# Score mask of a decoder kernel: two matmuls of 64 rows in place of two of 128 rows

## The edit

The mask is written by two matmuls that each use 64 rows of the array: the first bank from rows 0 to 63, the second from rows 64 to 127. The weights are no longer an identity but a 0/1 table `mask_rows` that picks, for each of the 128 output partitions, one of 64 mask rows: output partitions 0 to 31 take rows 32 to 63 of a half, all others the row of their place in their window. `mask_q` holds the same 64 rows in both halves. Number of matmuls, columns of each (512), type and banks stay as they were.

```diff
-        identb = sb("identb", [P, P], BF16)
+        mask_rows = sb("mask_rows", [P, P], BF16)
...
-            load(identb[:, :], a["identb"], s_const)
+            load(mask_rows[:, :], a["mask_rows"], s_const)
...
                 for par in range(2):
-                    mm(PS[par][:, :], identb[:, :], mask_q[:, :], start=True, stop=False, skip_group_check=True)
+                    rows = slice(64 * par, 64 * par + 64)
+                    mm(PS[par][:, :], mask_rows[rows, :], mask_q[rows, :], start=True, stop=False, skip_group_check=True)
...
-    mask_q = np.tile(np.concatenate([start, later], 1), (1, 4)).astype(bf)
+    mask_q = np.tile(np.concatenate([np.concatenate([win, win], 1), np.concatenate([start[0:WIN], win], 1)], 0), (2, 4)).astype(bf)
+    row, to = np.arange(P)[:, None] % 64, np.arange(P)[None, :]
+    mask_rows = (row == np.where(to < WIN, WIN + to, to % WIN)).astype(bf)
...
-        "ident": np.eye(P, dtype=np.float32), "identb": np.eye(P).astype(bf),
+        "ident": np.eye(P, dtype=np.float32), "mask_rows": mask_rows,
```

## The computation

```python
seq_p = jnp.pad(seq, ((1, 0), (0, 0)), constant_values=-1)
jt = jnp.concatenate([seq_p[:nw], seq_p[1:]], axis=1)
it = seq[:, :, None]
jb = jt[:, None, :]
mask = (it < jb) | (it > jb + w) | (jb == -1)
sim = jnp.einsum('bhwie,bhwje->bhwij', bq, bk2) * QK_SCALE
sim = jnp.where(mask, -jnp.finfo(sim.dtype).max, sim)
attn = jax.nn.softmax(sim, -1)
out = jnp.einsum('bhwij,bhwje->bhwie', attn, bv2)
```

## Where the time went without the edit

| | before |
|---|---|
| median of 3 runs | 948.35 us (945.67 to 950.31) |
| profiled execution, its own time | 947.93 us |
| its span | 946.1 us |
| mean granted TensorE clock | 0.981 |
| TensorE matmul busy | 886.1 us, 94% |
| VectorE busy | 760.8 us, 80% |
| ScalarE busy | 565.4 us, 60% |
| GpSimd busy | 470.5 us, 50% |
| chain that ended last: PE | 81% of the span |
| of it L784, the mask | 2% |

### One profiled run, no edit

How to read it: one execution, slowest core, us unless ns; L and a number is a source line. 1 busy time by engine, 2 the same in 40 slices (tenths; PEclk the granted TensorE clock), 3 DMA queues, 4 the chain that set the end, 5 groups by cost and what they waited for, 6 DMA issues and landing times.

```text
span 946.1 us, 36495 instructions
## 1 busy us (share of the span) xinstructions
PE 886.1 (94%) x15804; PEld 620.8 (66%) x15804; DVE 760.8 (80%) x1558; ACT 565.4 (60%) x1033; POOL 470.5 (50%) x440
## 2 busy tenths in 40 slices
PE   8776899999999999999999999999999999999985
PEld 5632467677666677776676767766667767767764
DVE  4465888898888898898798898898798898888542
ACT  3223557666656666765665765765666766765642
POOL 0146546636536636744735744753744653653400
PEclk9788999999999999999999999999999999999997
DMA  5101102201202201211210211210211210210100
GB/s 164 52 0 41 42 2 75 82 2 42 79 11 81 75 12 33 81 50 47 70 36 15 81 48 47 65 42 25 65 44 45 65 42 25 65 42 3 48 9 11
DMA packets 27327, 44.07 MB, mean 47 GB/s; under 512 B 4480, under 2 KB 15936, under 8 KB 27168
## 3 DMA queue, kind: packets, MB, share of 16 engines
q1 hardware_dynamic: 26480, 41.49, 15.5%
q10 hardware_dynamic: 688, 0.25, 0.1%
HBM read 18.84 MB, written 0.52 MB: 20 GB/s over the span
## 4 chain that ended last, share of the span: by engine, by line
PE 81%; issue 4%; DVE 4%; POOL 1%; ACT 1%; POOLq 0%; DVEq 0%
PE front L768 24%; PE front L775 9%; PE back L850 9%; PE weighed L826 8%; PE scores L795 7%; PE back L878 6%; PE front L807 5%; PE back L837 4%; PE back L930 3%; PE scores L784 2%; PE back L857 2%; PE back L871 1%; PE back L863 1%; POOL rope L1336 1%; DVE rope_b L1148 1%
## 5 line engine op out<-in xcount | busy, mean ns | idle before, releaser
L1328 POOL TENSOR_TENSOR rope<-rope,rope_b 128x512 f32<-128x512 f32 x192 | 242.4, 1273 | 160.8 <-DVE rope_b L1148 160.8
L768 PE MATMUL front<-wqkv,xk 128*128 128x512 f32 x576 | 298.1, 615 | 9.9 <-DVE rope_b L1148 8.3
L1336 POOL TENSOR_TENSOR rope<-rope,rnorm 128x512 f32<-128x512 f32 x192 | 196.4, 1045 | 44.9 <-DVE rnorm L1171 44.9
L995 ACT ACTIVATE sq<-front 128x512 f32<-128x512 f32 x192 | 114.9, 598 | 121.1 <-PE front L768 118.6
L1012 ACT COPY qk_t<-front 128x512 f32<-128x512 f32 x192 | 111.2, 592 | 97.4 <-PE front L775 97.4
L1144 DVE TENSOR_TENSOR rope<-front,rot 128x512 f32<-128x512 f32 x192 | 131.7, 686 | 44.6 <-ACT sq L995 38.4
L1125 DVE TENSOR_REDUCE ssq<-sq 128x8 f32<-128x512 f32 x192 | 127.8, 676 | 4.5 <-ACT sq L995 4.4
L1148 DVE TENSOR_TENSOR rope_b<-front,rot 128x512 f32<-128x512 f32 x192 | 130.5, 680 | 0.0
L768 PEld LDWEIGHTS front<-wqkv,xk 128*128 128x128 f32 x576 | 93.9, 193 | 54.2 <-issue 22.8
L775 PE MATMUL front<-ident,rope 128*128 128x128 f32 x768 | 114.1, 276 | 6.0 <-DVE rope_b L1148 5.2
L1349 POOL TENSOR_TENSOR rstd<-var,minus_half 128x2 f32<-128x2 f32 x24 | 17.0, 707 | 203.1 <-DVE var L1210 203.1
(11 more groups left out here) (213 smaller groups left out, 1308.6 us busy)
## 6 DMA issues: line engine op xcount, KB each, us to landing
v_late<-v SPq DMA_DIRECT2D x48, 390.0 KB, 3.8
wqkv<-in_wqkv SPq DMA_DIRECT2D x36, 256.0 KB, 2.8
v_late<-v SPq DMA_DIRECT2D x24, 130.0 KB, 3.6
wo<-in_wo SPq DMA_DIRECT2D x6, 512.0 KB, 4.0
w<-in_w SPq DMA_DIRECT2D x6, 341.0 KB, 3.0
w<-in_w SPq DMA_DIRECT2D x6, 192.0 KB, 2.6
qk_scale<-in_qk_scale SPq DMA_DIRECT2D x6, 128.0 KB, 4.3
o_t<-in_x_nb SPq DMA_DIRECT2D x2, 256.0 KB, 4.0
```

Source lines behind the costliest of these rows:

```text
L768: mm(bank[:, :], xk[:, b, t * P:(t + 1) * P], wqkv[:, c * CH:(c + 1) * CH], start=True, stop=True).then_inc(s_proj, 1)
L995: fn(sq[:, n % 4, :], bank_of("project", n)[:, :], ACT.Square).then_inc(s_sq, 1)
L1328: tt(ch, ch, rope_b[:, n % 4, :], ALU.add).then_inc(s_radd, 1)
L1336: tt(ch3, ch3, rnorm[:, t, c * HC:(c + 1) * HC].unsqueeze(2).broadcast_to([P, HC, DH]), ALU.mult).then_inc(s_rope, 1)
```

## A guess before measuring

TensorE, 94% busy, was taken to bound the kernel. Overlap takes 10.3 us off and shape changes give back up to 7.2, leaving 3.1 to 10.3; about 5 was chosen, 943.5 us, range 937.5 to 951.

## On the chip

The edit hardly moved the run time (-0.4%).

| | before | after |
|---|---|---|
| median time | 945.54 us (22 runs) | 942.27 us (22 runs) |
| after / before | | 0.996 (95% interval 0.9943 to 0.9978) |
| profiled execution, its own time | 947.93 us | 943.64 us |
| span | 946.1 us | 941.8 us |
| granted TensorE clock, mean | 0.981 | 0.977 |

By the ratio the change takes 3.8 us off (2.1 to 5.4 us by the interval); the two medians are 3.3 us apart. The median before is 945.54 us here, from 22 runs, where the table ahead of the prediction had 948.35 us from 3.

What follows compares the result with a forecast made beforehand.

Steps and rivals of the forecast that it cites:

- The pair overlaps fully, 10.3 us: On TensorE's chain, the two mask matmuls stream together: about 0.215 us in place of 0.43, 10.3 us off in all.
- A change of shape costs something: Around the masks, changing the tile shape has a price, such as 0.10 us lost before the first small product.
- Up to 0.15 us a stage for the change of shape: Into and out of the masks: 0.10 us gap plus 0.05 us open weight load, up to 7.2 us more in all.
- About 5 us off as the likeliest: Whole kernel: 943.5 us, between 3.1 us off with both prices paid in full and 10.3 us with neither.
- The opposite case, masks one after the other and both prices paid: At the masks, no overlap yet both shape changes paid: 7.2 us more, 955.5 us; slower by over 0.5% given 0.12.

## Afterwards

### Why the prediction was right, and where a step of it missed

The main cause: the two mask matmuls stand on the path that TensorE walks without a wait, and in separate halves of the rows they stream at the same time. This took 0.21 us off each of the 48 stages (the second mask starts 4 ns after the first, in place of 216), and 0.10 us of it was given back, because TensorE's array now changes its tile shape ahead of the masks too, from the 128 rows of the projection to 64 (525 ns from the projection's last pass to the first mask, in place of 429). The net 0.109 us a stage (a stage is one half of the heads of one pass, 48 in all) is 5.2 us; measured were 3.8 us, with an interval of 2.1 to 5.4.

- **The pair overlaps fully, 10.3 us.** Forecast from the small score products, which kept more than four tiles of the array busy. The overlap is right: with the pair issued twice, a second pair cost 0.216 us, the columns of a single matmul; with both masks in the same half of the rows they started 226 ns apart. The Trainium skill (TensorE: Matmul & The Clock Gate, the section Measured speedup vs the span model) gives a packed group the time of one matmul plus about 4 ns for each more; the trace agrees, with 3 to 4 ns.
- **A change of shape costs something.** Right, and it decides the size. The Trainium skill (TensorEngine Tiling (Array Packing), the section Tiling Modes) says that a change of the tiling mode drains TensorE; the trace agrees and prices it at 0.10 us, whether the rows change from 128 to 64, the columns from 128 to 32, or both at once. With eight masks of 64 rows and 32 columns the second gap went away and the kernel took 938.2 us.
- **Up to 0.15 us a stage for the change of shape.** This term was mis-sized. It added 0.05 us for a weight load lying open, read from the mean of 432 ns of a wide f32 matmul of 256 columns that follows the small products, against 379. That mean hides two passes: the first, whose load lies open, lasts 483 ns, the second 379, so it is 0.10 us once, and it is the same before and after the change. The bf16 masks pay next to nothing of the kind: load and matmul start together, and the mask lasts 387 ns, against 379 for a wide one, and against 376 for a second mask in the same half of the rows, whose load was done ahead. So about 0.01 us lies open. The term was also worded wrongly: the kernel before did pay the change behind the masks; only the one ahead of them is new. Measured: 0.096 us for the gap, about 0.105 us with the load.
- **About 5 us off as the likeliest.** The number holds (942.3 us against 943.5), but partly by luck. It was taken off a median of three executions, 948.35 us, 2.8 us above the 945.54 of all 22; and 0.15 us counted in full would have left 3.1 us, and 5 was chosen between that and 10.3. The reason that was given, that other engines take a little back, was shown by nothing: over the stretch from the first to the last mask 5.0 us of the 5.1 us came through. The ratio of 0.996 lies in the band within 0.5%, which was given 0.42, and not in the likeliest one, faster by over 0.5%, which was given 0.46.
- **The opposite case, masks one after the other and both prices paid.** Running both masks in the same half of the rows makes just this case. Its stages cost 0.10 us more than before, in place of the 0.15 that was forecast for this case; and yet the kernel took 941.4 us, no slower than the change itself. What its trace shows for this is a thing that the prediction didn't look at: stalls of TensorE inside the runs of small products, 27.3 us in the kernel before and 27.2 after the change, but 15.2 us in the one execution traced there. With 64 instructions added early in the stream the same kernel took 948.9 us, and the changed kernel 942.9. Part of the 7.5 us between 941.4 and 948.9 is granted clock, and the kernel before, too, was 1.4 us slower beside the second; 4.1 us are left without both. So a single variant's time could have passed a wrong theory or failed a right one by about as much as the whole effect.

What stays open: why the stalls shrank so much in that one kernel, and how far they differ from one execution to the next. They stand at one place of each 256 instructions, and TensorE never passed that place less than 2.18 us after the 16 KB instruction packet started, so the supply of instructions is the likely cause; in three of the eight places where this kernel lost a long stall the packet had started 4.9 to 5.5 us ahead, in place of 2.3 to 2.5. What was shown is that the stalls move with the stream and that their sum, with the stages, accounts for the stretch from the first mask to the last within 1.2 us in each of the eight traces.

### What to carry to other kernels

Small-row products in separate halves of the array run side by side for the price of one, but count the changes of tile shape around them: 0.10 us each here, half of the gain. Where work of one shape follows, give the new work that shape to the end (rows and columns), as the eight narrow masks did. And in a kernel that runs thousands of tiny matmuls, judge a change of a few microseconds by the distances in its own stage, compare whole times at a like granted clock, and shift the instruction stream once to see how much of the total is luck of where its blocks of 256 fall.

### What the runs showed of the hardware

- Eight matmuls of 64 rows, 32 output partitions and 512 bf16 columns, into two banks, start 3 to 4 ns apart (medians) and span 0.41 us together, against 0.387 for one.
- A change of tile shape costs 0.10 us of TensorE's time, for rows, for columns and for both at once. The weight load of the new shape waits for it too: in the wide shape the first mask's load began at 446.97, during the projection's last pass; with 64 rows it began at 447.42, with the mask itself. Where the masks had the narrow shape of the small products behind them, the first loads of these began 0.2 us ahead of the first product, while the masks streamed, and the gap was gone.
- Stalls of up to 1.8 us, from one product's start to the next, inside bursts where TensorE starts a small product every 10 ns (128 within 1.26 us) stood at one place in each 256 instructions. At 878 such places in seven traces TensorE never went on less than 2.18 us after the start of the instruction packet. 64 more instructions early in the program moved the stalls to other products, and one kernel's time by 7.5 us by the medians, 4.1 us at a like clock and against the kernel before beside it.
- In this kernel 0.01 less granted clock goes with 5.9 us more (122 executions of the eight kernels, 1.1 us left over); in the traces the level of 1.2 GHz stands only in the first 83 us and after 916 us.
